# Mixture-of-experts tail: seven of the 23 routed blocks cut from 256 rows to 128, with weights as the moving operand

**Profiler page.** One profiled execution on the slowest core, in us unless ns is written; L12 is line 12 of the kernel. 1 busy time (PEld: TensorE's weight loads), 2 busy tenths in 40 slices (PEclk: granted clock), 3 DMA queues, 4 the chain that ended last, 5 costly groups with the idle time before them and its releaser, 6 DMA issues. The chain is left out here.

```text
span 1115.6 us, 21863 instructions
## 1 busy us (share of the span) xinstructions
PE 1043.4 (94%) x7360; PEld 959.7 (86%) x7360; DVE 773.2 (69%) x2123; ACT 680.1 (61%) x1439; POOL 399.6 (36%) x485
## 2 busy tenths in 40 slices
PE   6799999999999999999996589999999999999995
PEld 5689888898888888888985469999999999999995
DVE  6777776787667877768775256435446878787874
ACT  6777667776677776677774152334336666666663
POOL 2545544545444455445544000730000232222222
PEclk9899999999999999999998889999999999999998
DMA  9600000000000000000000155973231333232332
GB/s 282 160 1 16 4 12 15 16 16 1 15 15 16 1 16 15 1 16 15 11 11 10 49 216 197 309 277 123 85 127 51 48 47 47 47 47 48 48 48 29
DMA packets 54856, 69.93 MB, mean 63 GB/s; under 512 B 10496, under 2 KB 50944, under 8 KB 53504
## 3 DMA queue, kind: packets, MB, share of 16 engines
q1 hardware_dynamic: 46624, 58.64, 17.0%
q0 software_dynamic: 8160, 10.38, 6.1%
HBM read 43.74 MB, written 25.26 MB: 62 GB/s over the span
## 5 line engine op out<-in xcount | busy, mean ns | idle before, releaser
L261 POOL TENSOR_TENSOR probs<-probs,rinv 128x256 f32<-128x256 f32 (+3 forms) x252 | 176.1, 730 | 180.9 <-DVE rinv L532 180.9
L1412 PE MATMUL gu<-xT_hi,ew_lo 128*128 128x256 f32 x780 | 220.6, 283 | 4.6 <-issue 2.6
L1414 PE MATMUL gu<-xT_hi,ew_hi 128*128 128x256 f32 x780 | 217.6, 279 | 0.0
L1413 PE MATMUL gu<-xT_lo,ew_hi 128*128 128x256 f32 x780 | 217.4, 279 | 0.0
L1062 POOL DMA_INDIRECT out<-y,meta x46 | 71.7, 1559 | 301.1 <-DVE y L1353 294.1
L508 DVE CUSTOM_DVE_ANT_0 probs<-scores,mask 128x256 f32<-128x256 f32 (+3 forms) x252 | 118.9, 489 | 76.8 <-issue 76.7
L340 ACT ACTIVATE probs<-probs,nbias,rq 128x256 f32<-128x256 f32 (+3 forms) x252 | 163.8, 652 | 0.0
L1412 PEld LDWEIGHTS gu<-xT_hi,ew_lo 128*128 128x128 f32 x780 | 147.5, 189 | 9.3 <-issue 9.3
L1413 PEld LDWEIGHTS gu<-xT_lo,ew_hi 128*128 128x128 f32 x780 | 147.5, 189 | 0.0
L1414 PEld LDWEIGHTS gu<-xT_hi,ew_hi 128*128 128x128 f32 x780 | 147.4, 189 | 0.0
L1103 ACT ACTIVATE h<-gu 128x512 f32<-128x512 f32 (+1 forms) x117 | 61.5, 526 | 138.2 <-PE gu L1414 138.2
(11 more groups left out here) (182 smaller groups left out, 2704.8 us busy)
## 6 DMA issues: line engine op xcount, KB each, us to landing
resident<-experts SPq DMA_DIRECT2D x10, 1920.0 KB, 9.0
slots_dram<-rows_out SPq DMA_DIRECT2D x2, 3047.5 KB, 23.9
xb<-slots_dram SPq DMA_DIRECT2D x23, 256.0 KB, 2.8
xb<-x2n_dram SPq DMA_DIRECT2D x16, 256.0 KB, 4.7
out<-y SPq DMA_DIRECT2D x16, 256.0 KB, 2.2
x_tok<-x SPq DMA_DIRECT2D x16, 128.0 KB, 2.4
probs<-Wq SPq DMA_DIRECT2D x8, 256.0 KB, 6.0
wo_raw<-Wo SPq DMA_DIRECT2D x4, 512.0 KB, 8.3
```

What stands on the lines that cost most here:

```text
L261: pool.tensor_tensor(row, row, scale, ALU.mult).then_inc(s_probs, 1)
L1412: nc.tensor.matmul(out_, a_lo, b_hi, start=first, stop=False)
L1413: nc.tensor.matmul(out_, a_hi, b_lo, start=False, stop=False)
L1414: return nc.tensor.matmul(out_, a_hi, b_hi, start=False, stop=last)
```

**Starting point.**

- time, median of 3 runs: 1115.44 us (1115.02 to 1115.58)
- the profiled execution's own time / its span: 1117.38 us / 1115.6 us
- mean granted TensorE clock: 0.979
- busy over the span: PE, DVE, ACT, POOL: 94%, 69%, 61%, 36%
- 750 to 800 us (shared blocks): PE, DVE, ACT busy: 49.93, 26.51, 21.08 of 50 us
- 1000 to 1050 us (routed blocks): PE, DVE, ACT busy: 49.58, 41.47, 33.04 of 50 us
- 1100 us to the end: PE, DVE, ACT busy: 3.03, 2.52, 0.85 of 16 us

**Reference program.**

```python
x = x + attention(layernorm(x))            # x: 4 x 512 x 256, 16 heads, 4 kv heads
xn = layernorm(x)                          # 2048 tokens, hidden 256
scores = sigmoid(xn @ w_router.T)          # 8 experts
topk_w, topk_i = top_k(scores, 2); topk_w /= sum(topk_w)
for each expert e: y_e = (silu(xn @ wg[e].T) * (xn @ wu[e].T)) @ wd[e].T   # inner 640
out = sum over a token's two experts of topk_w * y_e
out += two shared experts on all tokens    # same shapes
return x + out
```

**Change tried.** Of 23 routed blocks, 16 keep 256 rows and seven become half blocks of 128 rows. Each expert gets whole blocks, and at most one half block for a rest of up to 128 rows; a larger rest takes a whole block; a table on the chip tells each block's expert as before. In a half block the 128 rows are the stationary operand and the weights move (up to 512 columns at a time), so that its gate and up results come with rows on partitions, are multiplied there, and are turned by five transposes ahead of the down product, which runs one half block later. Its weights are split in four pieces, each after the use of the last piece in its place. The packed weights change their column order to suit. All rows' meta come in one load of 39 tiles, the result buffer is twice as large, the routed loops are unrolled, and the bookkeeping that assigns slots has some more VectorE steps.

```diff
-BLOCKS = TOP * BATCH * SEQ // ROWS + EXPERTS - 1
+FULL = TOP * BATCH * SEQ // ROWS
+HALVES = EXPERTS - 1
+BLOCKS = FULL + HALVES
...
-        parts.append(both.transpose(0, 3, 1, 2, 4).reshape(e, P, 2 * KT * count * P))
+        parts.append(both.transpose(0, 3, 2, 1, 4).reshape(e, P, 2 * KT * count * P))
...
-        y = sb("y", [P, BT, HID])
-        meta = sb("meta", [P, BT, META])
+        y = sb("y", [P, 2 * BT, HID])
+        meta = sb("meta", [P, SLOT_TILES, META])
...
+        def half_weights(pair, k):
+            wide = 2 * PAIRS[pair][1] * P
+            c = PAIR_AT[pair] + k * wide
+            return w_hi[:, c:c + wide], w_lo[:, c:c + wide]
+        def half_bank(pair):
+            wide = PAIRS[pair][1] * P
+            return gu[2 * pair][:, 0:wide], gu[2 * pair][:, wide:2 * wide]
...
-            load_meta(0)
-            with sp.Fori(0, BLOCKS - 2) as at:
-                sp.wait_ge(s_turned, at + ROUTED + 2)
-                load_rows(at + 2, 2)
-                sp.wait_ge(s_added, 32 * at + 32)
-                load_meta(at + 1)
-            sp.wait_ge(s_added, 32 * (BLOCKS - 1))
-            load_meta(BLOCKS - 1)
+            load_meta()
+            for at in range(2, BLOCKS):
+                sp.wait_ge(s_turned, at + ROUTED)
+                if at < FULL:
+                    load_rows(at, 2)
+                else:
+                    load_half(at - FULL)
             sp.wait_ge(s_xb, 16 * END)
-            sp.wait_ge(s_added, 32 * BLOCKS)
+            sp.wait_ge(s_added, 16 * SLOT_TILES)
...
+            def add_rows(tiles):
+                pool.wait_ge(s_added, 16 * tiles[0])
+                for r in tiles:
+                    pool.wait_ge(s_y, ROUTED * BT + RING2 + r + 1)
                     pool.indirect_dma_start(
                         out=out, out_offset=bass.IndirectOffsetOnAxis(
-                            ap=meta[:, a, EXPERTS:META].bitcast(mybir.dt.int32), axis=0),
-                        in_=y[:, a, :], in_offset=None, compute_op=ALU.add).then_inc(s_added, 16)
-            pool.wait_ge(s_owner, 1)
-            with pool.Fori(0, BLOCKS - 1) as at:
-                add_rows(at)
-            add_rows(BLOCKS - 1)
+                            ap=meta[:, r, EXPERTS:META].bitcast(mybir.dt.int32), axis=0),
+                        in_=y[:, r % (2 * BT), :], in_offset=None, compute_op=ALU.add).then_inc(s_added, 16)
+            pool.wait_ge(s_meta, 16)
+            for block_ in range(FULL):
+                add_rows((BT * block_, BT * block_ + 1))
+            for i in range(HALVES):
+                add_rows((FULL * BT + i,))
...
+            def half_work(n, before_, mine, following):
+                if n == HALF0:
+                    half_silu(n, 0)
+                    act.wait_ge(s_dn, n)
+                    half_piece_high(n, mine, LAST)
+                else:
+                    if n - 1 > HALF0:
+                        act.wait_ge(s_dn, n - 1)
+                        half_piece_high(n - 1, before_, "down")
+                    half_silu(n, 0)
+                    for part in range(2):
+                        half_h_high(n - 1, part)
+                if following is not None:
+                    half_turn_high(n + 1)
+                for pair in range(NP):
+                    if pair:
+                        half_silu(n, pair)
+                    if following is not None:
+                        half_piece_high(n + 1, following, pair)
...
+            def count_blocks():
+                totals()
+                count_over(singles)
+                step(nc.vector.tensor_scalar(edge[:, :], edge[:, :], float(P), None, ALU.add))
+                count_over(wholes)
+                step(nc.vector.tensor_tensor(singles[:, :], singles[:, :], wholes[:, :], ALU.subtract))
...
+            def scaled(r, bank_, mine):
+                if r >= 2 * BT:
+                    user = r - 2 * BT
+                    dve.wait_ge(s_added, 16 * (user + 1 if user >= FULL * BT else user // BT * BT + BT))
+                nc.vector.tensor_scalar(y[:, r % (2 * BT), :], dn[bank_][:, 0:HID], meta[:, r, bass.ds(mine, 1)],
+                                        None, ALU.mult).then_inc(s_y, 1)
...
+            def half_times_up(n, pair):
+                dve.wait_ge(s_silu, n * NP + pair + 1)
+                mine_h = half_h(n, *PAIRS[pair])
+                nc.vector.tensor_tensor(mine_h, half_bank(pair)[1], mine_h, ALU.mult).then_inc(s_mul, 1)
+            def half_turn_low(n):
+                dve.wait_ge(s_xT_hi, n + 1)
+                low(xT_lo[:, n % 2, :, 0:P], xt[:, :].rearrange("p (k r) -> p k r", k=KT)[:, :, 0:P],
+                    xT_hi[:, n % 2, :, 0:P], s_xT)
+            def half_h_low(n, part):
+                dve.wait_ge(s_hT_hi, (n - HALF0) * 2 + part + 1)
+                src, first, count_ = HALF_HT[part]
+                low(half_hT(h_lo, n, first, count_), src[:, 0:count_ * P].rearrange("p (a r) -> p a r", r=P),
+                    half_hT(h_hi, n, first, count_), s_hT)
+            def half_piece_low(n, expert, piece):
+                dve.wait_ge(s_w_hi, HALF_W[n, piece])
+                cols, to = half_cols(piece), half_place(n, piece)
+                low(w_lo[:, to], resident[:, bass.ds(expert, 1), cols].rearrange("p a c -> p (a c)"),
+                    w_hi[:, to], s_w)
+            def half_results(n, mine):
+                dve.wait_ge(s_dn, n + 1)
+                scaled(FULL * BT + n - HALF0, (n - HALF0) % 2, mine)
+            def half_work(n, before_, mine, following):
+                if n == HALF0:
+                    half_times_up(n, 0)
+                    half_piece_low(n, mine, LAST)
+                else:
+                    if n - 1 > HALF0:
+                        half_piece_low(n - 1, before_, "down")
+                    half_times_up(n, 0)
+                    for part in range(2):
+                        half_h_low(n - 1, part)
+                if following is not None:
+                    half_turn_low(n + 1)
+                for pair in range(NP):
+                    if pair:
+                        half_times_up(n, pair)
+                    if following is not None:
+                        half_piece_low(n + 1, following, pair)
+                    if n == HALF0 and pair == 0:
+                        results(n - 1, 2, before_)
+                if n > HALF0:
+                    half_results(n - 1, before_)
...
+            def half_gate_up(n, pair):
+                pe.wait_ge(s_mul, n * NP + pair + 1)
+                to = gu[2 * pair][:, 0:2 * PAIRS[pair][1] * P]
+                for k in range(KT):
+                    last = product(to, xT_hi[:, n % 2, k, 0:P], xT_lo[:, n % 2, k, 0:P], *half_weights(pair, k),
+                                   k == 0, k == KT - 1)
+                last.then_inc(s_gu, 1)
+            def half_flip(n):
+                pe.wait_ge(s_mul, n * NP + NP + RING3)
+                if n > HALF0:
+                    pe.wait_ge(s_hT, (n - HALF0) * 2)
+                for to, first, count_ in HALF_HT:
+                    src = half_h(n, first, count_)
+                    for j in range(count_):
+                        last = nc.tensor.transpose(to[:, j * P:(j + 1) * P], src[:, j * P:(j + 1) * P], eye[:, :])
+                    last.then_inc(s_flip, 1)
+            def half_down(n):
+                pe.wait_ge(s_w, HALF_W[n, LAST if n == HALF0 else "down"])
+                pe.wait_ge(s_y, ROUTED * BT + RING2 + FULL * BT + n - HALF0 - 1)
+                pe.wait_ge(s_hT, (n - HALF0) * 2 + 2)
+                for kt in range(IT):
+                    w1, w0 = half_down_weights(n, kt)
+                    hi, lo_ = (half_hT(t, n, kt, 1).rearrange("p a r -> p (a r)") for t in (h_hi, h_lo))
+                    last = product(dn[(n - HALF0) % 2][:, 0:HID], hi, lo_, w1, w0, kt == 0, kt == IT - 1)
+                last.then_inc(s_dn, 1)
+            def half_work(n):
+                if n > HALF0:
+                    pe.wait_ge(s_w, HALF_W[n, 0])
+                    pe.wait_ge(s_xT, n + 1)
+                    half_gate_up(n, 0)
+                    half_flip(n - 1)
+                if n + 1 < END:
+                    half_turn(n + 1)
+                for pair in range(1, NP):
+                    pe.wait_ge(s_w, HALF_W[n, pair] if n > HALF0 else highs_before(HALF0))
+                    half_gate_up(n, pair)
+                if n > HALF0:
+                    half_down(n - 1)
             work(0, 0, True, False)
@@ -1541,10 +1809,12 @@
                 work(m * 2 + SECOND + 1, 1, False, False)
                 work(m * 2 + SECOND + 2, 0, False, False)
             work(ROUTED - 1, 1, False, True)
-            with pe.Fori(0, (BLOCKS - 1) // 2) as m:
-                for j in range(2):
-                    work(m * 2 + ROUTED + j, j, True, True)
-            work(END - 1, 0, True, False, False)
+            for at in range(FULL):
+                work(ROUTED + at, at % 2, True, True)
```

(4 more changed lines are left out.)

**Forecast.** TensorE bounds whole routed blocks, VectorE the half blocks. 1115.4 - 22 (half blocks) - 3 + 4 (their edges) - 3 (end) + 3 (meta stall) + 1 (bookkeeping) gives about 1095, perhaps 1 less for loops: 1094 us, range 1086 to 1105.

**Outcome.** New time over old: 0.9782, so faster.

The changed kernel takes 1091.03 us (median of four runs) beside 1115.23 us of the kernel before on the same chip: ratio 0.9782, 95% interval 0.9764 to 0.9799. It is about 24 us faster.

What follows compares the result with a forecast made beforehand.

Steps and rivals of the forecast that it cites:

- the limit moves from TensorE to VectorE: In half blocks: TensorE falls to roughly 5 to 6 us each, while VectorE still needs 7.6 us and becomes the limit.
- 8.0 us for a half block: Time per half block against 11.1 us for a whole block; over seven half blocks about 22 us gained.
- the sum of durations, 7.6 us: VectorE's work in a half block: durations of weight low parts, three products, low parts of turned h and rows, and result.
- small gaps: Idle time between VectorE's instructions in a half block, taken to raise 7.6 us to 8.0 us.
- About 1 us for more bookkeeping: Added slot-assigning steps were to cost about 1 us in all.
- 0 to 4 us of stall for the large meta load: At the first routed block: the 4992-row load takes 12 to 20 us against 11.7 us of slack.
- The edges: First and last half block: 3 us gained, 4 us lost; kernel's end: about 3 us gained from meta load and final add.
- a net loss of 1 us: First and last half block: about 3 us gained by less splitting, about 4 us lost in the final serial chain.
- The end's path and the loops: Last meta load and one final add leave the end, about 3 us gained; unrolled loops and freed buffers, maybe 1 us.

**Why the total was right, and which steps were not.**

The forecast was 1094 us in a range of 1086 to 1105; the kernel takes 1091.03 us beside 1115.23 before. The main cause is the half blocks: with the last seven routed blocks at 128 rows, and the weights of their gate and up products moving, they come 6.66 us apart instead of about 11.2. From the 15th routed block's result to the last result the traces have 58.4 us after and 87.9 before, 29.5 us less. With the rest of the change alone (meta in one load, doubled result buffer, unrolled loops, 23 whole blocks) the kernel took 1112.24 us beside 1113.63, a gain of about 2 us, and 1.4 us of the 29.5 are there too, where the last load of meta no longer stands ahead of the last result. So 28.1 us come from the half blocks themselves.

**That the limit moves from TensorE to VectorE: right.** The splitting of 3840 weight columns is the same for 128 rows as for 256. VectorE is busy without a gap in the steady half blocks. With two of six gate and up products left out in them TensorE's busy time fell from 25.0 to 21.0 us in a stretch of 26.6, and the spacing stayed 6.66 us. With about a quarter of VectorE's weight columns left out (1024 of 3840) the spacing fell to 6.31 us and no further; TensorE was then busy in 26.4 of 26.6 us. So the two limits lie closer than I thought: I gave TensorE 5 to 6 us of a half block, and it is busy for 6.3.

**The size, 8.0 us for a half block: too high.** It measured 6.66, and 7 x (8.0 - 6.66) = 9.4 us are the forecast's largest error. The step that failed is the sum of durations, 7.6 us, with "small gaps" put on top. Instructions of VectorE that wait for nothing start about 0.08 us before the one ahead has ended: the piece of 1280 columns shows 1.48 us and is followed after 1.40. Over 11 instructions of a half block the durations add up to 7.5 us and the starts to 6.66. There were no gaps to add; there was an overlap to take off. The trace of before shows it too: a low part of h shows 0.69 us and is followed after 0.61:

```profile
692.73 0.69 DVE L1181 TENSOR_TENSOR h_lo<-h,h_hi 128x512 fp32r<-128x512 f32 x1 [0.70 <-ACT h_hi L1075]
693.34 0.68 DVE L1181 TENSOR_TENSOR xT_lo<-xt,xT_hi 128x512 fp32r<-128x512 f32 x1
```

The Trainium skill, "VectorE: DVE Perf Modes", in the section on the TRN2 errata, gives (N + 151) / 0.96 ns for a float32 addition of two tensors. For 1024 columns that is 1224 ns by estimate, and the trace agrees for the recorded duration of a low part (1219 ns), but the spacing in the trace is 1.13 us.

**About 1 us for more bookkeeping: wrong, it costs 5 to 6 us.** I counted a few more steps of VectorE and not where they stand. They stand in one run that grew from 2.5 to 5.7 us, ahead of the product that TensorE's next down product waits for. TensorE's idle time there went from 0.79 to 3.93 us, and behind it the granted clock was 0.50 from 696 to 702 us, the level of 1.2 GHz, where it had been 1.00. With the same steps spread over three places the clock stayed at 1.00, the two results around the place came 12.1 us apart instead of 17.6 (11.7 in the kernel before; 16.5 to 17.8 in the four traces of kernels with the longer run), and the kernel took 1081.30 us beside 1113.63: ratio 0.9703 against 0.9782 of the change. The Trainium skill, "TensorE: Matmul & The Clock Gate", Part 1, says that the throttled state is the default and activity releases it; by that rule idle time can cost more than itself, and here the trace agrees: 3.1 us of longer wait, 5.9 us of loss in this execution.

**0 to 4 us of stall for the large meta load: wrong, there was none.** Its 4992 short rows landed 5.3 us after the issue, where I had estimated 12 to 20, against 11.7 us from the issue to the first use. From the last shared to the first routed result it took 12.8 us, and 12.9 before. The estimate started from 1.8 to 3.9 us for 256 rows, a line that counts GpSimd's adds as well; the loads alone took 1.8 to 2.1.

**The edges: one right, one too small.** I gave 3 us for the last meta load and the second of two final adds. The tail from the last result to the end fell from 10.66 to 8.85 us, 1.8 us, and the 1.4 us ahead of the last result, which the kernel with the rest of the change alone has too, make it 3.2. For the first and the last half block I had a net loss of 1 us. Seven times 11.1 - 6.66 would be 31.1 us, and the half blocks gave 28.1, so their edges lost 3.0: the first half block's results come 8.8 us after the last whole block's, that whole block took 12.7 us instead of 11.2, and the serial chain at the end of the last half block leaves VectorE waiting for 1.78 and 2.26 us.

**How the total came right: in part by luck.** Against the forecast, the spacing gave 9.4 us more and the meta stall's 3 us did not come; the bookkeeping cost 4.9 us more and the edges of the half blocks 2. The end's path and the loops were within half a microsecond. The traces therefore lie 26.0 us apart for the forecast 21; the medians, 24.2 us apart, come closer still because the profiled execution of the kernel before was 2 us above its median.

**What the forecast did not ask** is which half of the design pays. With rows halved but the 128x128 weight tiles stationary again in the gate and up products, half blocks come 9.17 us apart, TensorE is busy all the time, and the kernel takes 1105.89 us beside 1115.03: about 9 us of gain in place of 24. Halving the rows alone does not halve TensorE's time here, since a matmul with its own stationary tile took 0.11 us for 128 moving columns as for 256. With the weights moving, the 512-column matmuls start 0.23 us apart and there are 18 per half block for gate and up instead of 60: 12 x 0.23 + 6 x 0.115 = 3.5 us against 60 x 0.11 = 6.6.

**What to carry to other kernels.**

Halve a tile only after asking, engine by engine, what does not halve with it: here the splitting of weights, which then sets the pace, and the loading of stationary tiles, which calls for making the small side stationary and the long side moving. To price an engine that becomes the limit, add the distances from start to start of its instructions in the trace, not their durations. Small serial steps are priced by where they stand: in one run, 3.2 us longer than before, they put two results 5.9 us further apart, because TensorE ran dry behind them and its granted clock fell; spread out, the same steps left those two results only 0.4 us further apart than before.

**What the runs showed of the hardware.**

- A float32 matmul pass with a new 128x128 stationary tile took 0.11 us for 128 and for 256 moving columns, and 0.23 us for 512. The Trainium skill, "TensorE: Matmul & The Clock Gate", section "LDWEIGHTS (loading the stationary operand)", gives P / 1.2 ns, 107 ns for 128 columns, and that fits the 0.11 us from start to start, though the record of a single load shows 0.19. The Trainium skill's section "Back-to-back issue gap" on that page has about 81 ns for a sustained stream at 128 columns and about 131 ns at 512; here they measured 110 and 230, and the measurement decides.
- Consecutive VectorE instructions without a wait between them overlapped by about 0.08 us by their recorded times.
- One DMA of 4992 pieces of 36 bytes landed in 5.3 us; 256 such pieces took 1.8 to 2.1.
- 3.93 us of idle TensorE were followed by a granted clock of 0.50 from 696 to 702 us; with the same wait in two other kernels it was 0.50 from 696 to 698 us, 0.71 and 0.77 in the next 2 us, and 1.00 from 700 us on. After 0.79 us of idle time the clock stayed at 1.00.
